# Writing block 0's engine programs call by call, in a new order, in an attention kernel on Trainium2

### What does this kernel compute?

```python
# x: (8, 2048, 512) f32, adj: (8, 2048, 2048) int32; B graphs of N nodes with H features
h = jnp.maximum(_layernorm(x, axis=-1), 0.0)
s_src = jnp.einsum('bnh,h->bn', h, attn_w_src)
s_dst = jnp.einsum('bnh,h->bn', h, attn_w_dst)
scores = s_src[:, :, None] + s_dst[:, None, :] + attn_b[0]
scores = jax.nn.leaky_relu(scores, negative_slope=0.2)
adj = adj.astype(jnp.float32) + jnp.eye(N)[None]
scores = jnp.where(adj == 0, -jnp.inf, scores)
attn = jax.nn.softmax(scores, axis=-1)
out = x + jnp.einsum('bij,bjh->bih', attn, h)
```

### What was edited?

The calls of the four engines for block 0, and those for block 1's search, are written one by one in place of the loops, in another order. GpSimd requests block 0's adjacency after three groups of norm scalars instead of four, and block 1's second to fourth adjacency pieces behind the gate additions of block 0. ScalarE makes the first three high parts of h between norms, and the low parts 1 to 7 of h at other places. VectorE takes three sums of dots ahead of the last statistics and the masks, makes d_steep ahead of the last search, and works scores of block 0 ahead of block 1's searches. TensorE waits at fewer places and has fewer filling matmuls ahead of block 0's products. The operations and the later blocks stay; left out of the diff below are constants that now serve blocks 2 and 3 alone, the helper `take_first_rows` (the two copies that stood in the loop), and the conditions of the pair loops, which now begin at pair 6.

```diff
@@ -382,18 +377,29 @@
             nc.gpsimd.tensor_copy(ident_h[:, 0, :], ident_f[:, :]).then_inc(consts_ready, 1)
             nc.gpsimd.memset(ones_row, 1.0).then_inc(consts_ready, 1)
             pool.wait_ge(consts_ready, CONSTS)
-            for n in range(4):
-                norm_scalars(n)
+            norm_scalars(0)
+            norm_scalars(1)
+            norm_scalars(2)
             load_adj(0, 0)
             load_adj(0, 1)
+            norm_scalars(3)
             norm_scalars(4)
             norm_scalars(5)
             load_adj(0, 2)
+            load_adj(0, 3)
             norm_scalars(6)
-            load_adj(0, 3)
-            for k in H_HI_CAST:
-                cast_h(k)
-            for b in range(Q):
+            cast_h(3)
+            cast_h(4)
+            cast_h(5)
+            cast_h(6)
+            load_adj(1, 0)
+            add_gate(0, 2)
+            add_gate(0, 3)
+            load_adj(1, 1)
+            load_adj(1, 2)
+            load_adj(1, 3)
+            cast_h(7)
+            for b in range(1, Q):
                 if b + 1 < Q:
                     for g in range(G):
                         load_adj(b + 1, g)
...
@@ -510,38 +521,94 @@
                                  scale=-2 * H_SCALE).then_inc(ones_column_ready, 1)
             act.wait_ge(consts_ready, CONSTS)
             nc.scalar.activation(minus_ident[:, :], ident_h[:, 0, :], ACT.Copy, scale=-1.0).then_inc(minus_ident_ready, 1)
-            for t in range(T):
-                normalise(t)
-                if t == 1:
-                    act.wait_ge(rows_spread, 1)
-                    nc.scalar.activation(w_dst_b[:, :], acc_rest[:, 0:H], ACT.Copy).then_inc(spread_taken, 1)
-                    nc.scalar.activation(bias_steep[:, :], turn_ps[:, 0, 0:1], ACT.Copy, scale=STEEP).then_inc(spread_taken, 1)
-                for k in TURNED_BEHIND.get(t, ()):
-                    take_turned(k)
-                    if k > 0:
-                        take_dots(k - 1)
+            normalise(0)
+            normalise(1)
+            take_first_rows()
+            normalise(2)
+            normalise(3)
             high_part_of_h(0)
-            take_dots(len(TURNED) - 1)
+            take_turned(0)
+            take_turned(1)
+            normalise(4)
+            normalise(5)
+            take_turned(2)
+            normalise(6)
+            normalise(7)
+            take_turned(3)
+            normalise(8)
+            normalise(9)
+            take_turned(4)
+            take_turned(5)
+            normalise(10)
+            take_dots(0)
             high_part_of_h(1)
+            take_dots(1)
+            normalise(11)
+            take_dots(2)
+            take_dots(3)
+            take_turned(6)
             high_part_of_h(2)
-            take_s_row(0)
+            take_turned(7)
+            take_dots(4)
+            take_dots(5)
+            normalise(12)
+            normalise(13)
+            take_dots(6)
+            take_dots(7)
+            normalise(14)
             low_part_of_h(0)
+            normalise(15)
             open_pair(0, 4)
+            low_part_of_h(1)
+            low_part_of_h(2)
             open_pair(0, 5)
             open_pair(0, 6)
-            for m in range(1, 7):
-                low_part_of_h(m)
+            low_part_of_h(3)
+            low_part_of_h(4)
+            take_s_row(0)
+            low_part_of_h(5)
+            low_part_of_h(6)
+            low_part_of_h(7)
             take_first_gate_row(0)
             take_first_gate_row(1)
             first_exponentials(0)
             first_exponentials(1)
-            for u in range(1, SINGLES):
-                high_half(u)
-                exponentials(u)
-                if u == 1:
-                    low_part_of_h(7)
-
-            for q in range(PAIRS):
+            take_s_row(1)
+            high_half(1)
+            exponentials(1)
+            high_half(2)
+            exponentials(2)
+            high_half(3)
+            exponentials(3)
+            exponentials(4)
+            exponentials(5)
+            high_halves(2)
+            exponentials(6)
+            exponentials(7)
+            high_halves(3)
+            exponentials(8)
+            exponentials(9)
+            high_halves(4)
+            exponentials(10)
+            exponentials(11)
+            high_halves(5)
+            open_pair(1, 0)
+            open_pair(1, 1)
+            open_pair(1, 2)
+            open_pair(1, 3)
+            open_pair(1, 4)
+            open_pair(1, 5)
+            exponentials(12)
+            open_pair(1, 6)
+            open_pair(1, 7)
+            exponentials(13)
+            high_halves(6)
+            exponentials(14)
+            exponentials(15)
+            high_halves(7)
+            take_gate_row(1)
+
+            for q in range(K - AHEAD, PAIRS):
                 b, k = q // K, q % K
                 if q + AHEAD < PAIRS:
                     exponentials(2 * (q + AHEAD))
...
@@ -668,6 +733,12 @@
                 nc.vector.scalar_tensor_tensor(gate[:, columns], high_part[:, columns], -1.0, d_max[:, columns],
                                                ALU.mult, ALU.subtract).then_inc(gate_ready, count // 2)
 
+            def set_d_steep():
+                wait_all_d(dve)
+                nc.vector.tensor_scalar(d_steep[:, :], dots[:, :, 0], -STEEP, None, ALU.mult).then_inc(d_steep_ready, 1)
+                nc.vector.tensor_scalar(d_raised[:, :], dots[:, 0:SINGLES, 0], LOG_P_SCALE, None,
+                                        ALU.add).then_inc(d_raised_ready, 1)
+
             def close_first(part):
 
                 columns = slice(part * HALF, (part + 1) * HALF)
@@ -765,43 +836,46 @@
                                                ALU.mult, ALU.add).then_inc(main_added, 1)
 
             nc.vector.memset(filler, 0.0).then_inc(filler_ready, 1)
-            for k in range(K):
-                norm_stats(k)
+            norm_stats(0)
+            norm_stats(1)
+            norm_stats(2)
+            norm_stats(3)
+            norm_stats(4)
+            norm_stats(5)
+            norm_stats(6)
             sum_dot(8, 0)
             sum_dot(9, 0)
-            set_s_steep(0)
-            set_s_lo(0)
+            norm_stats(7)
             sum_dot(10, 0)
             make_masks(0, 0)
+            sum_dot(11, 0)
+            set_s_steep(0)
             open_pair(0, 0)
             open_pair(0, 1)
+            make_masks(0, 1)
+            sum_dot(12, 0)
             search(0, 1)
-            sum_dot(11, 0)
-            make_masks(0, 1)
+            sum_dot(13, 0)
             open_pair(0, 2)
+            set_s_lo(0)
+            make_masks(0, 2)
+            open_pair(0, 3)
             search(0, 2)
-            sum_dot(12, 0)
-            open_pair(0, 3)
-            search(0, 3)
-            make_masks(0, 2)
-            sum_dot(13, 0)
             sum_dot(14, 0)
             sum_dot(15, 0)
+            search(0, 3)
             make_masks(0, 3)
             search(0, 4)
             search(0, 5)
             open_pair(0, 7)
             search(0, 6)
+            set_d_steep()
             search(0, 7)
             fold(0)
-            wait_all_d(dve)
-            nc.vector.tensor_scalar(d_steep[:, :], dots[:, :, 0], -STEEP, None, ALU.mult).then_inc(d_steep_ready, 1)
-            nc.vector.tensor_scalar(d_raised[:, :], dots[:, 0:SINGLES, 0], LOG_P_SCALE, None,
-                                    ALU.add).then_inc(d_raised_ready, 1)
             set_s_steep(1)
-            set_s_lo(1)
             gates(0, 0, W // 2)
             gates(0, W // 2, W // 2)
+            set_s_lo(1)
             close_first(0)
             score_first(0)
             close_first(1)
@@ -815,9 +889,46 @@
             low_half(1)
             close_unit(3)
             score_unit(3)
+            close_pair(2)
             low_half(2)
-
-            for q in range(PAIRS):
+            score_unit(4)
+            score_unit(5)
+            close_pair(3)
+            low_half(3)
+            score_unit(6)
+            low_halves(2)
+            score_unit(7)
+            score_unit(8)
+            score_unit(9)
+            score_unit(10)
+            low_part_of_h(4)
+            low_halves(3)
+            score_unit(11)
+            score_unit(12)
+            make_masks(1, 0)
+            make_masks(1, 1)
+            low_halves(4)
+            make_masks(1, 2)
+            low_part_of_h(5)
+            search(1, 1)
+            low_halves(5)
+            search(1, 2)
+            search(1, 3)
+            make_masks(1, 3)
+            score_unit(13)
+            score_unit(14)
+            search(1, 4)
+            search(1, 5)
+            low_part_of_h(6)
+            search(1, 6)
+            search(1, 7)
+            fold(1)
+            low_halves(6)
+            score_unit(15)
+            gates(1)
+            low_part_of_h(7)
+
+            for q in range(K - AHEAD, PAIRS):
                 b, k = q // K, q % K
```

(132 more changed lines are left out.)

### What did one profiled run look like?

How to read it: one execution, slowest core, us unless ns; L and a number is a source line. 1 busy time by engine, 2 the same in 40 slices (tenths; PEclk the granted TensorE clock), 3 DMA queues, 4 the chain that set the end, 5 groups by cost and what they waited for, 6 DMA issues and landing times.

```text
span 217.8 us, 4643 instructions; the slowest of 8 cores (216.5 to 217.8 us)
## 1 busy us (share of the span) xinstructions
PE 209.6 (96%) x1778; PEld 117.7 (54%) x1778; DVE 167.9 (77%) x309; ACT 139.4 (64%) x211; POOL 38.4 (18%) x69
## 2 busy tenths in 40 slices
PE   6999998899999999999999999999999999999992
PEld 2478753355555555555555555555555555555551
DVE  0698799898999999999994989999537896532014
ACT  3299879688899559968983849796418374441000
POOL 2378950350000056000001600000024000000000
PEclk9999999999999999999999999999999999999999
DMA  5997999999995019999610891200209920000005
GB/s 125 294 308 130 153 177 218 199 165 194 201 155 106 0 27 177 127 199 185 161 32 20 132 225 56 74 0 3 52 0 156 227 99 6 0 3 0 0 3 193
DMA packets 14570, 24.95 MB, mean 115 GB/s; under 512 B 1099, under 2 KB 8019, under 8 KB 14548
## 3 DMA queue, kind: packets, MB, share of 16 engines
q0 software_dynamic: 9472, 15.47, 44.8%
q1 hardware_dynamic: 4928, 9.18, 13.4%
q10 hardware_dynamic: 148, 0.01, 0.0%
HBM read 21.76 MB, written 4.20 MB: 119 GB/s over the span
## 4 chain that ended last, share of the span: by engine, by line
PE 63%; DVE 11%; issue 6%; ACT 3%; DVEq 1%; ACTq 0%
PE acc L953 18%; PE acc L948 18%; PE acc L949 18%; DVE score L725 3%; PE acc_rest L968 2%; PE acc_rest L972 2%; PE acc_rest L970 2%; DVE best L625 2%; ACT prob L487 1%; DVE h_lo L591 1%; ACT prob_hi L502 1%; DVE prob_lo L733 1%; ACT open_d L429 1%; DVE mask L603 1%; DVEq L86 0%
## 5 line engine op out<-in xcount | busy, mean ns | idle before, releaser
L949 PE MATMUL acc<-h_lo,prob_hi 128*128 128x460 f16 x256 | 91.5, 357 | 0.0
L948 PE MATMUL acc<-h_hi,prob_hi 128*128 128x460 f16 x256 | 91.4, 357 | 0.0
L953 PE MATMUL acc<-h_hi,prob_lo 128*128 128x460 f16 x256 | 90.7, 358 | 0.0
L487 ACT ACTIVATE prob<-score,dots 128x512 f32<-128x512 f32 x63 | 42.8, 715 | 21.8 <-DVE score L725 21.6
L740 DVE SCALAR_TENSOR_TENSOR prob_lo<-prob,prob_hi 128x1024 f16<-128x1024 f32 x30 | 36.6, 1221 | 12.6 <-ACT prob_hi L502 12.6
L502 ACT ACTIVATE prob_hi<-prob 128x1024 f16<-128x1024 f32 x30 | 31.7, 1057 | 16.4 <-PE acc L953 14.2
L953 PEld LDWEIGHTS acc<-h_hi,prob_lo 128*128 128x128 f16 x256 | 24.5, 97 | 25.2 <-DVE prob_lo L733 0.5
L349 POOL DMA_DIRECT2D mask<-gate_row x11 | 14.3, 1791 | 117.0 <-ACT gate_row L467 105.5
L949 PEld LDWEIGHTS acc<-h_lo,prob_hi 128*128 128x128 f16 x256 | 24.7, 97 | 18.8
L948 PEld LDWEIGHTS acc<-h_hi,prob_hi 128*128 128x128 f16 x256 | 24.7, 96 | 18.8
L429 ACT ACTIVATE open_d<-mask,dots 128x512 f16<-128x512 f16 x48 | 30.8, 706 | 1.2 <-DVE mask L603 1.2
(11 more groups left out here) (95 smaller groups left out, 201.3 us busy)
## 6 DMA issues: line engine op xcount, KB each, us to landing
mask<-in_adj POOLq DMA_DIRECT2D x16, 512.0 KB, 18.2
mask<-gate_row POOLq DMA_DIRECT2D x11, 512.0 KB, 8.9
x_sb<-in_x SPq DMA_DIRECT2D x8, 512.0 KB, 9.7
out<-x_sb SPq DMA_DIRECT2D x16, 256.0 KB, 3.0
h_hi<-h_full POOLq DMA_DIRECT2D x5, 256.0 KB, 12.1
s_row<-s_rows SPq DMA_DIRECT2D x2, 256.0 KB, 3.3
w_src_b<-in_w_src SPq DMA_DIRECT2D x1, 256.0 KB, 6.2
s_rows<-s_turned SPq DMA_DIRECT2D x2, 2.0 KB
```

The lines of the kernel that those rows point to most:

```text
L487: nc.scalar.activation(prob[:, q % 2, half, :], score[:, q % 2, half, :], ACT.Exp, bias=dots[:, j, 0:1]).then_inc(prob_ready, 1)
L948: nc.tensor.matmul(out_main, p_hi, hi[:, 0:MAIN], start=start, stop=False)
L949: nc.tensor.matmul(out_main, p_hi, lo[:, 0:MAIN], start=False, stop=False)
L953: return nc.tensor.matmul(acc[(FIRST[b] + w) % BANKS][:, 0:MAIN], p_lo, hi[:, 0:MAIN], start=False, stop=stop)
```

### How long did it take before?

| | before |
|---|---|
| median of 3 runs | 220.35 us (220.28 to 220.96) |
| profiled execution, span of its slowest core | 217.8 us |
| span of the cores, lowest to highest | 216.5 to 217.8 us |
| TensorE matmuls busy | 209.6 us (96% of the span) |
| VectorE busy | 167.9 us (77%) |
| ScalarE busy | 139.4 us (64%) |
| GpSimd busy | 38.4 us (18%) |
| granted TensorE clock, mean of the cores | 0.996 to 1.000 of full speed |

### What happened to the run time?

Change in run time: +1.6%.

The changed kernel took 224.63 us (median of 6 executions, 223.96 to 229.20) against 220.94 us for the kernel before (median of 6): the ratio is 1.0164, 95% interval [1.0134, 1.0194], so it is slower by 3.7 us.

A forecast was written before the change was run, and what follows sets the result against it. TensorE was taken to bound the kernel from the first product on; -0.2 to -0.5 us at the search's end and about 0.3 us behind it bring that 0.5 to 0.8 us sooner: 219.8 us (218.4 to 221.5 us, 8 times in 10).

The forecast's parts named there:

- from the first product on TensorE bounds the kernel: Main product: 64 units at 2.67 us take 170.7 us, from about 42.6 to 213.3 us of the 217.8 us span.
- an earlier request would close VectorE's wait for the first adjacency: Ahead of the first product: adjacency requested at 15.48 us comes about 2 us sooner, which can close VectorE's 1.25 us wait.
- a dot sum put ahead of the last statistics would wait about 1.5 us for its norm: After the seventh statistics: VectorE waits about 1.5 us, as tile 8's sum needs a norm coming some 0.6 us later.
- the work behind the search would be 0.3 us shorter: From the fold at 38.13 us to s_lo at 39.08 us: losing d_steep and s_lo saves about 0.3 us.
- a stall of 0.2 us in units 2 to 4: Inside block 0: scores and additions ahead of low halves may stall units 2 to 4 by 0.2 us.
- the sum: Ahead of the first product: -1.25 and +1.5 us, less most of 0.80 us, then about 0.3 us off behind the search.
- the way to the other side: Ahead of the first products: fewer fillers, engines waiting or a falling clock give 221.8 us; slower by over 0.3%, chance 0.23.
- VectorE's rows: VectorE's timeline ahead of the first product, from which that product was forecast to come 0.5 to 0.8 us sooner.

### Why was the prediction wrong?

The main cause of the measured loss is TensorE's clock. The change cut the filling matmuls (fillers), matmuls whose results nobody reads, between the turns of h and the dot sums from 33 to 14, and took away the one behind each low sum. (A turn is four fp32 transposes of 128x128, a dot sum eight fp32 matmuls of 2 columns, and a low sum, which gives a low part of h, begins with two fp32 matmuls of 512 columns; all stand ahead of the first product.) The granted clock then fell from full to half on all eight cores, on the slowest from about 19 to 36 us, and turns, dot sums and low sums took up to 1.9 times as long (a turn's row 1.09 instead of 0.64 us). On that core ScalarE waited 3.3 us for turns and VectorE 4.9 us for norms, and the first low part of the probabilities, which came at 41.5 to 42.8 us on the cores before, came at 43.4 to 48.0 us. With 14 fillers given back and all else of the change kept, the kernel took 220.27 us instead of 224.63 us; with nothing changed but the 33 fillers taken out of the kernel before, it took 222.63 us instead of 220.87 us. And in the changed kernel itself the cores that kept a mean clock of 0.992 took 216.3 to 217.2 us, no more than cores of the kernel before, and those at 0.958 took 221.3 to 223.0 us. What half clock costs depends on the program around it: the kernel before without its 33 fillers ran at half clock for 17 to 21 us on every core, longer than the changed kernel, and lost only 1.8 us.

The prediction's steps, one by one:

- It said that from the first product on TensorE bounds the kernel, at 2.67 us a unit, and that the change is worth what it moves the first product. Right: 81 of the main product's first matmuls ended in 54 us before and after, and from the first low part to the end of the span it took 175.0 us on the slowest core before and 174.6 us on the slowest after. Between these two cores the first low part moved by 5.2 us, the span by 4.8 us.
- It said that an earlier request would close VectorE's wait for the first adjacency (1.25 us). The wait did close, but the step is only half right. The request came 0.8 us sooner on the slowest core, not about 2 us, and VectorE reached the mask 2.2 us later than before, since its seventh group of statistics started 1.2 us later (18.22 against 17.01 us) and it waited for norms behind it.
- It said that a dot sum put ahead of the last statistics would wait about 1.5 us for its norm. Right in kind and size: 0.5 to 1.9 us on the cores of the changed kernel (0.80 us on the slowest), 1.0 to 2.3 us with 14 fillers given back.
- It said that the work behind the search would be 0.3 us shorter. The sum was too large by 0.2 us: from the fold, the last step of the search, to the first low part of the probabilities it was 4.64 us before and 4.54 us on a core of the changed kernel with 14 more fillers. What was taken out of VectorE's list there had stood beside TensorE's turn of the result, and VectorE now waits 0.22 us for that turn. In the changed kernel as it was made it waits 0.41 us, and the stretch took 4.73 us: nothing was gained.
- It feared a stall of 0.2 us in units 2 to 4. There was no loss: the stretch from the first low part to the end was 0.3 to 0.4 us shorter on seven of the cores (174.6 to 174.9 us against 175.0 to 175.1 us); the eighth lost its clock once more, at 44 to 48 us, and took 176.1 us.
- The step that failed is that the sum was made of VectorE's waits alone, with TensorE's stretch ahead of the products at no cost. Fewer filling matmuls and a falling clock were named, but only as the way to the other side, with chance 0.23 for a loss, a search that ends 1.5 us later and a time of 221.8 us. In place of a stretch at no cost the runs showed one that ran at half clock for 7 to 17 us on every core. The fold at the end of the search came at 38.7 to 43.2 us instead of 36.3 to 38.1 us, 5.1 us later on the slowest core (43.24 against 38.13 us), and the time was 224.63 us. The diff showed that `fill` calls were removed, and the profile before, with a 9 for the clock in all slices, tells that the clock was held, not that it would hold without them.

With 14 fillers given back the kernel took 220.27 us against 220.91 us, a gain of 0.6 us (the ratio's interval allows 0.1 to 1.6 us) where 0.5 to 0.8 us had been worked out from VectorE's rows. That the number agrees is partly luck. The sum had the search end sooner and the first product with it; the profiled executions show the fold at 37.3 to 38.9 us against 36.3 to 38.1 us before and the first low part at 41.9 to 43.7 us against 41.5 to 42.8 us, so not sooner. About 0.3 us of the gain lies behind the first low part (174.6 to 174.9 us against 175.0 to 175.1 us), where a small loss was feared. What is shown is that the new order of the other three engines costs nothing beside a TensorE that has 28 fillers and none of its old waits, and so keeps its clock; where it gains, the traces do not settle.

The Trainium skill, in "TensorE: Matmul & The Clock Gate", section "HAM oscillation — how this bites in real kernels", describes how a wait of TensorE between groups of matmuls can bring its clock to half, so that the next group starts slow. This case agrees only in part: on the slowest core TensorE stood nearly idle from 14 to 15 us (0.12 us busy), but the matmuls behind that gap still ran at full clock, and the clock was at half only from 19 us on. The low clock cannot be put down to a wait alone: in the kernel before without its fillers the clock stayed at half for 15 us in which TensorE is listed as busy throughout.

What stays open: why the changed kernel with TensorE's old waits and 33 fillers put back took 233.0 to 235.5 us in three of its four executions. It is not the clock, since its cores at 0.984 or 0.985 took 224.9 to 226.8 us and those of the changed kernel at 0.981 to 0.984 took 217.9 to 219.2 us; its only trace is of an execution that took 446 us and does not tell more. Open too is why the fall comes so much later on some cores than on others in one execution.

### What carries over to other kernels?

Before a matmul whose result nobody reads is removed, ask what clock the real work behind it will get, and read the granted clock in the stretch, not the mean (a mean of 0.962 hid 17 us at half). Fillers have a price on both sides: with 14 fillers between turns and dot sums the changed kernel was 4.4 us slower than with 28, and with 34 it was 1.2 us slower than with 28, since every filler stands in the program of an engine that others wait for. When the cores of one execution differ in their granted clock, set their spans against it before running anything: here that alone told the clock from the order. When a change touches several engines, run one engine's new program alone as well. TensorE's new program in the kernel before cost 6.0 us, and the other engines' new order took 2.2 us of it back; but such a run also mixes in how the new program meets the old order.

### What did the runs show of the hardware?

- A TensorE that the profile lists as busy for 15.00 of 15 us was granted half its clock throughout (kernel before without its 33 fillers, core 3, 20 to 35 us, turns, dot sums of 2 columns and low sums). On core 2 of the changed kernel with 28 fillers between turns and dot sums, in the same stretch of time, the clock was 1.00 at a busy time of 14.62 us.
- The same program lost its clock at different times on the eight cores: in the changed kernel at about 19 us on the slowest, only after 24 us on the fastest, and with spans from 218.1 to 222.6 us in one execution. Before, they were within 1.3 us. In its six executions a core's span went with its mean granted clock: 216.3 to 217.2 us at 0.992, 221.3 to 223.0 us at 0.958.
- At half clock a dot sum (8 weight loads and 8 matmuls of 2 columns, fp32) took 1.71 instead of 0.95 us, a turn 1.09 instead of 0.64 us, a low sum's first half 2.04 instead of 1.08 us.
